# First two slices of x and Wq by two queues, one float32 output block, fewer warming matmuls

## What was changed

SyncE's queue loads x of slices 0 and 1 alone, and ScalarE's queue loads Wq of these slices, both from the beginning. For these two slices the first output block is one float32 matmul on the operands as loaded, in place of three fp32r matmuls on their parts; it waits for the two loads only, and VectorE rounds and subtracts only the other three blocks of Wq. `WARM_UP` goes from 10 to 8 matmuls of 128 columns (each is two instructions in the trace).

```diff
 BANKS = 8
 P_RING = 4
 MAGS = 2
-WARM_FLAT, WARM_UP = 2, 10
+WARM_FLAT, WARM_UP = 2, 8
+WHOLE_SLICES = 2
 
 WVM_BANKS = (4, 5, 6, 7)
 O_BANKS = (0, 1, 2, 3)
...
         t_s = sb("t_s", [KT, ROWS])
 
 
-        xt0_in, wq0_in = sem("xt0_in"), sem("wq0_in")
-        xw_in = [sem(f"xw_in{c}") for c in range(1, C)]
+        xt0_in, wq0_in, xt1_in, wq1_in = sem("xt0_in"), sem("wq0_in"), sem("xt1_in"), sem("wq1_in")
+        xw_in = [sem(f"xw_in{c}") for c in range(2, C)]
+        xt_in, wq_in = [xt0_in, xt1_in] + xw_in, [wq0_in, wq1_in] + xw_in
         wk_in = [sem(f"wk_in{c}") for c in range(C)]
         bias_in, bm_in, ident_in_sem, x_in = sem("bias_in"), sem("bm_in"), sem("ident_in"), sem("x_in")
         block_in = [sem(f"block_in{k}") for k in range(SLOTS)]
...
                 sp.dma_start(adj_s[:, b % ADJ_SLOTS], adj[b]).then_inc(adj_in[b % ADJ_SLOTS], 16)
 
             sp.dma_start(xt_s[:, 0], xw[0][:, 0:ROWS]).then_inc(xt0_in, 16)
-            sp.dma_start(wq_s[:, 0], xw[0][:, ROWS:]).then_inc(wq0_in, 16)
-            for c in range(1, C):
-                sp.dma_start(xw_s[:, c], xw[c]).then_inc(xw_in[c - 1], 16)
+            sp.dma_start(xt_s[:, 1], xw[1][:, 0:ROWS]).then_inc(xt1_in, 16)
+            for c in range(2, C):
+                sp.dma_start(xw_s[:, c], xw[c]).then_inc(xw_in[c - 2], 16)
             sp.dma_start(bias_c[:], biases).then_inc(bias_in, 16)
             for c in range(C):
                 sp.dma_start(wk_s[:, c], Wk[c * P:(c + 1) * P]).then_inc(wk_in[c], 16)
...
 
             for c in range(C):
                 if c < C - 1:
+                    split = range(1 if c < WHOLE_SLICES else 0, C)
+                    if c < WHOLE_SLICES:
+                        pe.wait_ge(xt_in[c], 16)
+                        pe.wait_ge(wq_in[c], 16)
+                        pe.matmul(bank[:, 4], wq_s[:, c, cols(0)], xt_s[:, c], start=c == 0, stop=False,
+                                  skip_group_check=True)
                     pe.wait_ge(xt_hi, c + 1)
-                    for o in range(C):
-                        pe.wait_ge(wq_hi, c + 1)
+                    pe.wait_ge(wq_hi, c + 1)
+                    for o in split:
                         pe.matmul(bank[:, 4 + o], wq_h[:, c, cols(o)], xt_h[:, c], start=c == 0, stop=False,
                                   skip_group_check=True)
                     pe.wait_ge(xt_lo, c + 1)
-                    for o in range(C):
+                    for o in split:
                         pe.matmul(bank[:, 4 + o], wq_h[:, c, cols(o)], xt_l[:, c], start=False, stop=False,
                                   skip_group_check=True)
                     pe.wait_ge(wq_lo, c + 1)
-                    for o in range(C):
+                    for o in split:
                         pe.matmul(bank[:, 4 + o], wq_l[:, c, cols(o)], xt_h[:, c], start=False, stop=False,
                                   skip_group_check=True)
                 else:
...
                 act.activation(bank[:, first:first + PAIR], r_rows[:].unsqueeze(1).broadcast_to([P, PAIR, ROWS]),
                                ACT.Copy).then_inc(seeded, 1)
 
-            act.wait_ge(xt0_in, 16)
-            act.activation(xt_h[:, 0], xt_s[:, 0], ACT.Copy).then_inc(xt_hi, 1)
-            for c in range(1, C):
-                act.wait_ge(xw_in[c - 1], 16)
+            act.dma_start(wq_s[:, 0], xw[0][:, ROWS:]).then_inc(wq0_in, 16)
+            act.dma_start(wq_s[:, 1], xw[1][:, ROWS:]).then_inc(wq1_in, 16)
+            for c in range(C):
+                act.wait_ge(xt_in[c], 16)
                 act.activation(xt_h[:, c], xt_s[:, c], ACT.Copy).then_inc(xt_hi, 1)
 
             def round_wk(o):
...
                 minus_hi(lo_part[:, two], raw[k][:, two], hi_part[:, two]).then_inc(piece_lo, 1)
 
             for c in range(C):
-                dve.wait_ge(*((wq0_in, 16) if c == 0 else (xw_in[c - 1], 16)))
-                dve.tensor_copy(wq_h[:, c], wq_s[:, c]).then_inc(wq_hi, 1)
+                dve.wait_ge(wq_in[c], 16)
+                split = slice(P if c < WHOLE_SLICES else 0, D)
+                dve.tensor_copy(wq_h[:, c, split], wq_s[:, c, split]).then_inc(wq_hi, 1)
                 dve.wait_ge(xt_hi, c + 1)
                 minus_hi(xt_l[:, c], xt_s[:, c], xt_h[:, c]).then_inc(xt_lo, 1)
                 dve.wait_ge(wq_hi, c + 1)
-                minus_hi(wq_l[:, c], wq_s[:, c], wq_h[:, c]).then_inc(wq_lo, 1)
+                minus_hi(wq_l[:, c, split], wq_s[:, c, split], wq_h[:, c, split]).then_inc(wq_lo, 1)
             dve.wait_ge(bias_in, 16)
             dve.tensor_scalar(bk_scaled[:], bias_c[:, 1], SCALE, None, ALU.mult).then_inc(bias_op, 1)
             dve.wait_ge(bias_op, 1)
```

## The program it belongs to

```python
q = x @ Wq.T + bq                      # x is (4096, 512), Wq (512, 512)
k = key @ Wk.T + bk
v = value @ Wv.T + bv
s = (q @ k.T) / 64 * adj               # (4096, 4096)
s = where(abs(s) < 1e-5, -1e9, s)
o = softmax(s, axis=-1) @ v
out = layernorm(x + o @ Wm.T + bm)
```

## Baseline

| | |
|---|---|
| measured, 3 runs | median 232.0 us (231.79 to 265.08) |
| profiled execution | 231.32 us, span 229.5 us |
| spans of the 8 cores | 228.8 to 229.5 us |
| granted TensorE clock, by core | 0.994 to 0.998 |
| TensorE busy | 223.6 us, 97% of the span |
| share of TensorE in the chain that ended last | 96% |
| VectorE / ScalarE busy | 84% / 51% |

### Profiler output for the unedited kernel

The page is one execution under the profiler, slowest core; times in us unless marked ns, Lnnn a source line. Parts: engine busy times, 40 slices in busy tenths (PEclk is TensorE's granted clock), DMA queues, the critical chain, the costliest instruction groups (busy, mean ns, idle before and its releaser), DMA issues.

```text
span 229.5 us, 2551 instructions; the slowest of 8 cores (228.8 to 229.5 us)
## 1 busy us (share of the span) xinstructions
PE 223.6 (97%) x996; PEld 186.2 (81%) x996; DVE 193.8 (84%) x211; ACT 117.4 (51%) x131; POOL 20.4 (9%) x16
## 2 busy tenths in 40 slices
PE   8999999999999999999999999999999999999991
PEld 8888888888888888888888888888888888888880
DVE  3589989796199999998899999999999999843763
ACT  3267887553167657743415765655555565311221
POOL 0003200000000000000013007500000000005031
PEclk9999999999999999999999999999999999999999
DMA  6899994006999597692502952504160000000022
GB/s 138 287 322 328 327 287 154 4 0 178 300 304 330 198 298 202 211 289 81 174 0 66 240 160 86 167 16 149 47 173 0 0 3 0 0 0 0 3 77 106
DMA packets 10429, 32.74 MB, mean 143 GB/s; under 512 B 817, under 2 KB 1201, under 8 KB 8370
## 3 DMA queue, kind: packets, MB, share of 16 engines
q1 hardware_dynamic: 10274, 32.45, 46.2%
q10 hardware_dynamic: 144, 0.13, 0.2%
HBM read 31.53 MB, written 1.05 MB: 142 GB/s over the span
## 4 chain that ended last, share of the span: by engine, by line
PE 96%; DVE 1%; issue 1%; POOL 0%; POOLq 0%; DVEq 0%
PE bank L256 30%; PE bank L254 30%; PE bank L255 30%; PE bank L267 2%; PE bank L275 1%; PE bank L279 1%; PE bank L283 1%; PE bank L264 1%; PE bank L347 0%; PE bank L340 0%; PE bank L343 0%; DVE y L726 0%; DVE stats L733 0%; POOLq L84 0%; POOL rs L503 0%
## 5 line engine op out<-in xcount | busy, mean ns | idle before, releaser
L254 PE MATMUL bank<-qp_h,hi 128*128 128x512 f32 x128 | 49.8, 389 | 0.0
L255 PE MATMUL bank<-qp_l,hi 128*128 128x512 f32 x128 | 49.8, 389 | 0.0
L256 PE MATMUL bank<-qp_h,lo 128*128 128x512 f32 x128 | 49.8, 389 | 0.0
L254 PE MATMUL bank<-p_h,hi 128*128 128x512 f32 x124 | 48.2, 389 | 0.0
L255 PE MATMUL bank<-p_l,hi 128*128 128x512 f32 x124 | 48.2, 389 | 0.0
L256 PE MATMUL bank<-p_h,lo 128*128 128x512 f32 x124 | 48.2, 389 | 0.0
L516 DVE TENSOR_TENSOR lo<-raw,hi 128x1024 fp32r<-128x1024 f32 x34 | 42.0, 1244 | 0.1
L381 ACT ACTIVATE hi<-raw 128x1024 fp32r<-128x1024 f32 x34 | 35.4, 1047 | 7.8 <-DMA raw<-keyT_in 7.8
L454 ACT ACTIVATE p_h<-t_s 128x1024 fp32r<-128x1024 f32 (+1 forms) x17 | 17.2, 1010 | 32.7 <-PE bank L256 32.6
L438 ACT ACTIVATE mag<-t_s 128x1024 f32<-128x1024 f32 (+1 forms) x17 | 17.2, 1012 | 32.6 <-DVE t_s L585 32.6
L585 DVE TENSOR_TENSOR t_s<-bank,adj_s 128x1024 f32<-128x1024 f32 (+1 forms) x17 | 19.7, 1161 | 10.7 <-DMA adj_s<-adj_in 6.8
(11 more groups left out here) (96 smaller groups left out, 250.3 us busy)
## 6 DMA issues: line engine op xcount, KB each, us to landing
raw<-keyT_in SPq DMA_DIRECT2D x8, 1024.0 KB, 11.0
adj_s<-adj_in SPq DMA_DIRECT2D x8, 1024.0 KB, 8.9
raw<-value_in SPq DMA_DIRECT2D x8, 1024.0 KB, 7.0
xw_s<-xw_in SPq DMA_DIRECT2D x3, 512.0 KB, 8.1
wk_s<-Wk_in SPq DMA_DIRECT2D x4, 256.0 KB, 9.6
raw<-WmT_in SPq DMA_DIRECT2D x1, 1024.0 KB, 17.1
raw<-Wv_in SPq DMA_DIRECT2D x1, 1024.0 KB, 9.4
y<-x_in SPq DMA_DIRECT2D x1, 1024.0 KB, 8.0
```

Of the source, the lines that this page charges most:

```text
L254: pe.matmul(dst, ah, bh, start=start, stop=False, skip_group_check=True)
L255: pe.matmul(dst, ah, bl, start=False, stop=False, skip_group_check=True)
L256: return pe.matmul(dst, al, bh, start=False, stop=stop, skip_group_check=True)
```

## Forecast, written ahead of the run

TensorE was taken to bound the kernel. Earlier start -0.85, dearer first blocks +0.55 and +0.18, shorter wait before slice 1 -0.1: about -0.2 us, giving 231.8 us, between 231.1 and 232.6.

## Measured

New time over old: 1.0093, so slower.

The changed kernel took 234.14 us (median of 4 runs, 233.45 to 234.43) against 231.89 us before: a ratio of 1.0093, 95% interval 1.0068 to 1.0118. It is slower by 0.9%, where a tenth of a per cent faster was forecast. The profiled execution took 234.15 us, with a span of 232.1 us.

A forecast was written before the change was run, and what follows sets the result against it.

The forecast's parts named there:

- two queues should bring slices 0 and 1 no later: First loads: splitting them over two queues delays neither slice 0 nor slice 1; no time of its own in the sum.
- The strongest way to the other side: First loads: late issue or worse DMA sharing idles TensorE about a microsecond after warming, pace doubles later; 233.2 us, no chance given.
- The clock's moment: TensorE's pace doubles early in slice 0, at the same moment after the change; two slow float32 matmuls, one fast.
- The removed warming: Before slice 0: four warming instructions of 0.21 us fall away, slice 0 starts at about 5.03, not 5.88: -0.85 us.
- The dearer float32 block: First output blocks: slice 0's costs 1.6 to 1.7 us, not about 1.1 (+0.55); slice 1's 0.85, not 0.67 (+0.18).

## Review

### Why the prediction was wrong

**Main cause.** The loads on two queues make slice 0 late on one core of each pair of cores. The shorter warming ends before the data are there, so that TensorE idles, and on some of these cores it then runs slice 0 at half clock. The slowest core is the time: in the profile after, its slice 0 began 0.95 us later than on the same core before and took 1.80 us longer. With the four loads put back on one queue, and the float32 blocks and the short warming kept, the loss of 0.9% went to 0.9989 of the time before (interval 0.9972 to 1.0007). Two queues alone cost 0.23%, the shorter warming alone 0.25%, both together 0.75% (0.51 to 0.99), the whole change 0.93% and, measured again on another chip, 0.76%. By the middle values the pair costs more than the sum of its parts, though their intervals don't rule out the sum. The count of long cores says it more plainly: spans over 231 us are 1 of 80 with two queues, 3 of 64 with the short warming, and 14 of 80 with both.

**The step that failed: "two queues should bring slices 0 and 1 no later".** It was assumed and rested on no row. In the profile after, slice 0 was complete (x and Wq) at 4.03 to 4.20 us on four cores and at 5.49 to 6.97 on the other four; before, at 4.33 to 5.61; in the changed kernel with one queue, at 4.13 to 4.69 on all eight. On the slowest core the last of slice 0, 524 thousand bytes, came when 1,022 thousand or more had come (by the rates of its windows). On the same core of the changed kernel with all four loads on one queue it was complete within the first 633 thousand. The Trainium skill, "DMA: Bandwidth & Descriptors", section "Queues, rings and completion order", states that each DMA engine takes turns between the queues for which it has work, a packet at a time. By that rule ScalarE's Wq shares each engine with all that SyncE has issued, x of slice 1 and later slices too, and the last part of slice 0 is pushed back; the bytes above agree. Within one core that is what the late half of the cores show. But the early half, on the same two queues, had slice 0 complete after 658 to 702 thousand. What splits them shows in pairs: in all five traced executions with two queues one core of each of the pairs 0 and 1, 2 and 3, 4 and 5, 6 and 7 was early and moved 575 to 654 thousand bytes from 2 to 4 us, and the other was late and moved 422 to 488; on one queue each core moved 506 to 600.

**The forecast was for one core, the time is that of the slowest of eight.** All its rows were of core 0, which before the change had slice 0 complete at 4.33 us. On five of the eight cores it was complete only at 5.32 to 5.61, so that a slice 0 begun at 5.03 was out of reach there without an earlier landing. The median core span after is 229.2 us in both measurements, and before it is 229.4 on either chip of the experiments, which is near the -0.2 us of the forecast, but by luck: it lies between the early half of the cores, which gained up to a microsecond (228.2 us on the shortest), and the late half, which lost up to three. Core 0 itself was early and went from 229.5 to 228.4 us, 1.1 less: slice 0 began 5.88 - 4.47 = 1.41 us earlier where 0.85 was forecast, and slices 0 and 1 gave back 0.51 of it. None of this gain reaches the metric. A change that widens the spread between cores loses by its worst draw.

**The strongest way to the other side was the right one, and was left out of the range.** The prediction named split loads that share the DMA engines worse, an idle microsecond after the warming and a slow clock, ending at 233.2 us, and left that time out of its range of 231.1 to 232.6. The idling was 2.32 us on the slowest core, not 1. The two terms were 0.95 us for the later start and 1.80 for slice 0 itself, of which the half clock is about 1.6: a core of the same execution that idled 0.86 us and ran slice 0 at the full clock took 3.00 us for it, against 4.63.

**The clock's moment was wrong too.** It was expected to double early in slice 0, as on core 0 before. After, the 16 warming instructions took 2.88 us on core 0, where three other cores took 3.62, the slow pace throughout; so the pace doubled during the warming. The moment differs from core to core, before the change too: its 20 warming instructions took 4.47 us on core 0 and 3.76 on core 7. On core 0 this made the float32 block of slice 0 cost fast matmuls and not slow ones, two instructions in 1.02 us, and slice 0 began at 4.47 and not 5.03. On the slowest core it shortened the warming from 3.6 to 3.0 us, which lengthened the gap. That the pace is low at first and doubles under work is also what the Trainium skill says, "TensorE: Matmul & The Clock Gate", section "What's actually happening": the throttled state is the default and activity releases it. These traces agree, with 421 ns for a warming instruction at first and 275 at the end.

**What was right.** The removed warming did let slice 0 start earlier where its data were there: at 4.7 to 5.2 us on all cores of the kernel with one queue, against 5.5 to 6.2 before. Part of this is the earlier landing of Wq there, at 4.1 to 4.7 us in place of 4.3 to 5.6. The dearer float32 block is small: slice 1 took 0.18 us more on the slowest core, as forecast, and with two queues leaving the blocks out changed nothing that could be measured (1.0075 without, 1.0076 with). With one queue and the short warming the time was 1.0025 (1.0000 to 1.0049) without the blocks and 0.9989 with them; these two kernels also differ in how slice 1 is loaded, and which of the two matters wasn't tried. And with one queue most of the earlier start was given back, because slice 1 was not there yet: seven of eight cores waited 0.2 to 1.4 us for it.

**What stays open.** The short warming on one queue lost 1 to 2 us in four of eight executions, and none of these was traced, so that their cause is argued only by likeness: on two of the long cores the mean granted clock was 0.988, as on the cores that fell to half clock. Why one traced long core of the change ran at half pace after idling for only 0.90 us isn't known. What the two cores of a pair share, so that one gets ahead with two queues, no run shows. Nor was it tried why the DMA engines of most cores delivered so little from 4 to 5 us, with one queue as with two (61 to 111 GB/s on all eight cores of the changed kernel with one queue, against 242 to 350 from 6 to 7 us).

### What to carry to other kernels

Here a second queue issued Wq of slice 0 at 0.73 us in place of 1.16, and slice 0 was complete on the last core at 6.97 us in place of 4.69. If the first operands should come first, try them in order on one queue, and count the bytes that arrive before the operand is complete; the kernel before shows that one queue alone doesn't settle it. Ahead of a kernel whose first load varies from core to core, warming matmuls are a bridge as well as a heater; shorten them only as far as the latest core allows. When the metric is the slowest of eight cores, read the first landing on every core before forecasting, not on one, and look whether early and late cores come in pairs.

### What the runs showed of the hardware that was not expected

- The landing of slice 0's x with two queues is split, not spread: 3.8 to 4.2 us on four cores of each of the five profiles, and 5.2 to 6.8 on the other four, always one of each pair (0 and 1, 2 and 3, 4 and 5, 6 and 7).
- On cores whose clock had risen in the warming, it held after idle stretches of up to 1.77 us and was at half after the five of 1.97 to 2.32 us, for the next 3 us. In one case, a core of 231.4 us in the second measurement of the change, matmuls ran at half pace after only 0.90 us of idling. On that core the warming had run at the slow pace throughout, as on a core of the first measurement that ran at full pace after 0.86 us.
- The record of the granted clock is not complete: on that core it reads 1.00 in every window while its two float32 instructions take 2.04 us in place of 1.02. The durations show the clock where the record doesn't.
- A longer warming is not a fixed bridge: when the clock rose during it, 20 instructions took 3.35 us in place of 4.47, and the gap came back. In the kernel before they took 3.76 to 4.47 us over the eight cores.
